# The first chunk of an eight-core hybrid layer: diagonals built on VectorE, the bias split on 16 partitions, the ternary weights made later, seven weight blocks staged through x's buffer

### Which function is being tuned?

```python
x = x + A(layernorm(x))        # h = A*h + x B^T (128 states); C h + x*D
x = x + FFN(layernorm(x))      # ternary weights times their scale
x = x + B(layernorm(x))
x = x + FFN(layernorm(x))

def A(x):    ...   # linear scan over 128 states, 4096 positions
def FFN(x, weight):
    scale = max(mean(abs(weight)), 1e-5)
    return einsum('bsi,oi->bso', x, clip(round(weight / scale), -1, 1) * scale)
def B(x):
    x_branch, z = split(x @ W_in)                  # 1024 -> 2 x 2048
    x_conv = silu(conv4(x_branch) + conv_b)        # 4 taps, depthwise
    dt_low, Bm, Cm = split(x_conv @ W_x)           # 64, 16, 16
    dt = sigmoid(dt_low @ W_dt + b_dt) * 0.099 + 0.001
    h = exp(dt * A) * h + dt * x_conv * Bm         # 2048 channels x 16 states
    y = (sum(h * Cm) + x_conv * D) * silu(z)
    return y @ W_out
```

### What does the change do?

The diagonals (dgm) are built by VectorE instead of GpSimd, from their place later in the order. The bias of the convolution is laid out on 16 partitions while it is split into three bf16 parts, which go to three rows of a scratch tensor and come back in one transfer (cbl). The ternary weights are made later in the order. The weight blocks are taken in the order 0 to 11; blocks 5 to 11 are all loaded into x's buffer (area X) and cast into one half of s_yg (dest 2). The shifts of all chunks are new.

```diff
-START = {'in': 1.6, 'in2': 1.8, 'wf': 1.7, 'dgm': 1.5, 'dgms': 0.4, 'dgs': 12.0, 'dqs': 31.5, 'tsum': 4.2, 'tgt': 8.0, 'tern': 9.0, 'wd': 16.875,
+START = {'in': 1.6, 'in2': 1.9, 'wf': 1.7, 'dgm': 14, 'dgms': 0.2, 'dgs': 12.0, 'dqs': 31.5, 'tsum': 3.0, 'tgt': 4, 'tern': 14, 'wd': 6.0,
         'wk': 23.875, 'ws': 1.15}
-ORD = [0, 1, 4, 5, 2, 6, 3, 7, 8, 9, 10, 11]
-LOAD = {0: 3.5, 1: 9.2, 2: 12.3, 3: 15.0, 4: 14.5, 5: 20.5, 6: 20.0, 7: 26.0, 8: 29.0, 9: 32.0, 10: 59.0, 11: 61.0}
-CAST = {0: 9.0, 1: 12.3, 4: 20.4, 5: 24.0, 2: 25.5, 6: 27.5, 3: 29.5, 7: 30.0, 8: 33.0, 9: 54.5, 10: 60.0, 11: 65.0}
-AREA = {0: 'V', 1: 'V', 2: 'A', 3: 'B', 4: 'V', 5: 'V', 6: 'V', 7: 'A', 8: 'B', 9: 'X', 10: 'X', 11: 'X'}
+ORD = [0, 1, 2, 3, 4, 5, 6, 7, 8, 9, 10, 11]
+LOAD = {0: 3.5, 1: 9.2, 2: 12.3, 3: 14.0, 4: 16.0, 5: 30.0, 6: 34.0, 7: 38.0, 8: 42.0, 9: 46.0, 10: 50.0, 11: 54.0}
+CAST = {0: 9.0, 1: 12.3, 2: 17.0, 3: 19.0, 4: 21.0, 5: 33.0, 6: 37.0, 7: 41.0, 8: 45.0, 9: 49.0, 10: 53.0, 11: 57.0}
+AREA = {0: "V", 1: "V", 2: "A", 3: "B", 4: "V", 5: "X", 6: "X", 7: "X", 8: "X", 9: "X", 10: "X", 11: "X"}
 DEST = {0: "0", 1: "1", 2: "0", 3: "1"}
-DEST.update({4: "D", 5: "D", 6: "D", 7: "D", 8: "D", 9: "0", 10: "2", 11: "0"})
+DEST.update({4: "D", 5: "2", 6: "2", 7: "2", 8: "2", 9: "2", 10: "2", 11: "2"})
...
-    cb_rest, cb_part = s_dts[DTR:DTR + 1, :], [s_cb[0:1, :], s_xc[DTR:DTR + 1, 3072:4096].bitcast(BF16), s_xc[DTR:DTR + 1, 8192:9216].bitcast(BF16)]
+    cb_rest, cb_part = s_dts[DTR:DTR + NJ, 0:128], [s_xc[DTR:DTR + NJ, 3072 + 64 * i:3136 + 64 * i].bitcast(BF16) for i in range(3)]
...
                     elif k == "cbd":
-                        sp.wait_ge(cbs, 3 + 2 * st[1])
-                        sp.dma_start(out=s_cb[1 + st[1]:2 + st[1], :], in_=cb_part[1 + st[1]]).then_inc(done_on, 16)
+                        sp.wait_ge(cbs, 1 + 2 * st[1])
+                        sp.dma_start(out=d_cb3[st[1]].rearrange("(j m) -> j m", j=NJ), in_=cb_part[st[1]]).then_inc(done_on, 16)
+                    elif k == "cbl":
+                        for i in range(3):
+                            sp.wait_ge(*after("cbd", i))
+                        sp.dma_start(out=s_cb, in_=d_cb3[:, :]).then_inc(done_on, 16)
...
-                    if k == "dgm":
-                        j = st[1]
-                        pool.wait_ge(ready, 1)
-                        for i in range(4):
-                            pool.tensor_scalar_mul(conv0[j // 8][:, 512 * (j % 8) + 128 * i:512 * (j % 8) + 128 * (i + 1)], s_ident[:, :],
-                                                   s_cw[:, 4 * j + i:4 * j + i + 1])
-                        pool.tensor_scalar_mul(s_xc[:, 4096 + 128 * j:4096 + 128 * (j + 1)], s_ident[:, :], s_Db[:, j:j + 1]).then_inc(sem[k], 1)
...
-                    if k == "tsum":
+                    if k == "dgm":
+                        j = st[1]
+                        v.wait_ge(ready, 1)
+                        for i in range(4):
+                            v.tensor_scalar_mul(conv0[j // 8][:, 512 * (j % 8) + 128 * i:512 * (j % 8) + 128 * (i + 1)], s_ident[:, :],
+                                                s_cw[:, 4 * j + i:4 * j + i + 1])
+                        v.tensor_scalar_mul(s_xc[:, 4096 + 128 * j:4096 + 128 * (j + 1)], s_ident[:, :], s_Db[:, j:j + 1]).then_inc(sem[k], 1)
```

More of the change, by code:

```diff
@@ new lines @@
+    "kYkRkKkDkCkEkCkEkCkEkCkEkHkGkHkIkIkBj8j+j9j5j+j9j4j9j8j4j5j4kukqknkokkkkkkkjkhkikfkdkekckbkbkYkXkmkkkfkZkYkZkckbkckckdkWkRkTkSkNkSkSkNkSkRkM"
+    "kOkAkAkBkCkCkBkDkEkEkCkGkDkHkEkIkGj+kBj-kCkEkGkGkIkHkIkLkKkKkLkMkEkAkCkBj8kBkAj8kBkAj7j9kCkDkBkEkDkEjIjIjIjMjOjSjUjzjzjzjzj1j1j3j5j5lNlOiRdQ"
+    "dRdSk+lJlSjulCkylClIlmhvhwjrkBkBkQj-j4kljpjikLjbjUjsjmjfihioiiijifiZiaiViPiRi4i3i4jIi8i+jejTjVjejTj4j8jyjzjxjvjzjtjvjsjrjvjpjrjojmjqjkjmjjji"
+    "jmjgjijfjejhjbjdjajZjdjajbjZjYjcjWjXjVjVjYjSjTjRjRjUjOjPjNjNjQjKjLjIjJjMjGjHjEjFjHjCjDjAjBjDi+i-i8i9i-i6i7i4i5i7iwixiujejcjYjUjQjMjIjEjAi8iy"
@@ new lines @@
+    "iliXiKh9hwhuhxhshmfrfShKg5g8g1gVgVd9fCfTfsfDg4gngrgkgKgJdke9fQe1e4gdgdgWgWhKgggMf6gAf3gAgJgIf+gEgHf9f+f9fwgAfsgAgFgDf5grgHfuf-gAgCf-f9gFgFfz"
+    "fpfsf3f-fhf4gAf3gAgFgagUgMf2gHf9gAf6gAgKgZgMfRfWf6gEgDf0gAfzf8f-gagUgBgff1f4gAf7gAgFgZgIfPfTfzf3gefygAfvf8gBgXgLfvgfgWf7gAgVf7gAgXgMgCfZfjfz"
+    "f6gef3gAf0f6f5gAf5fegbgSgOgAgKgAgFgJgEfIfLfxf0gVgDgAgCf+gBgvgdf-gbgIf7gAf7gAgFgigRfKfNf4f7gDfzgAfxgAgFgagUf-gWgOf5gAgTf7gAgUgMgLfDfEf3f-gnf0"
+    "gAfzf6f4gvgdeydDfCe4e9fGenfAeEflfoezc0fRfIfNfMesete7fFf0gXgYf+f-f9f4f3gjgbgLgAgHgAgFgigVfMfRfxfygef9gAf5gAgFgagif-gXgQf4gAgVf7gAgWgMgYfRfXf8"
@@ new lines @@
+    "f-gnf0gAfzf6f4gtgcf+gjgbgNgAgJgAgLghgQfBfCfxfygef-gAf+gAgHgagUf-gXgQf9gAf8f+gFgZgMfRfXgIgKgmf2gAf1f6f5gYgQf-gjgaf2gAgMf3gAgOgMgGfBfCfxfzgef7"
+    "gAf3gAgBgFf8gCgegVgFgAgCgAgGgJgEfcfefyf7gaf5gAf3f9gAgYgTgAgdgMf7gAf8gAgJgYgQfCfDf0f6gFf0gAfxgAgGgZgUf-gWgOf6gAgNf-gAgPgMgIfKfSf3f-gdf4gAf3gC"
+    "gDgJf8gQejfXfIfJfpfJfgeCfogBgQeXfyfkfxfyfTfUeafrf+f5f9gVgVggglf9gegWgHgAgEgAgIgIf9fSfbf4f+gef7gAf5f8gCgLgIf-gegPf4gAgCf7f9gFgFf-fRfXf1f6gGfz"
+    "gAfvgAgJf7f2f+gOgHf9gAf6gAgFgJgEfZfjf4f-gQf0gAfzgAgHgYgQf-gYgCf6gAf7gAgHgVgMfKfNf3f+gAf0gAfzgAgIgZgQf+gWgOf9gAgNf9gCgQgNgFfRfpf3f-gaf2gAf1gD"
@@ new lines @@
+    "gFgFf8fxgdgUgIgAgFgCgHgJgEfrfwf0f-gaf9gAf7f9gBgYgTf-gdgMf2gAf9gAgMgYgMf2f6f0f6gFf3gAf3gAgLgagVf+gWgOf7gAgMgJgAgPgPgLfzgFf+gCgdgGgAgFgCgEgagV"
+    "f3d-fxfmf5gFfngJgCgJgDf6dyf+f3f8f1fWgCf+gAf+gPgSf9f+f9gNf-gegWgHgAgHgAgFgagPf+gBf6f9gff-gAf9gAgjgTgCf-gYgRf8gAgNf7gAgOgKf0fmfzf8f-gff0gAfzgA"
+    "gMf3fzf+gcgTgOgAgPgAgCf-gCfpgPgKgMgMgHgAgEgAgQf+gCf-gKf9f7gAgLf+gMf6f8f6f+f3f-fygEgAgCf+gIf-fzf-fygDf-gAgCgCf8gEgBf3f3f-gAgFf-f6gAf4f+gCf3fu"
+    "f4gDf7f-gAf+gCgIf+f0ftf1f7f9f7f2gAf0gDgGf6fvfrf0ftf5gAf+f-gAf1frfXfaf0gCf4f1gAfzf+gCf8fwfVfwf9f0gAgCf2f9gFgFflfbfqf6f9f3ftgAfqgAgLf6f3gKfhgJ"
@@ new lines @@
+    "f7gBgDf8f9gAgGf-gKfTgMf9gDgDf2f4f+gDf+f5f9f9f+gVgUfkf9f0f+gAf9gAgGf6f+f0f4f3f-f6f2gAf1f9gEf+f0fWf0fvf+gAgCgDf9gFgFfrf+gCf4f6f-gEgAgFgAgSf6fx"
+    "fUgBf5gKgAgSgEgHgDf-gOgRgIgJf9gNgAgJf+gHgAgHfhf1fvgCgAgJgAgHf+gDgCgGgCgFf3gKgAgJgCgHgBgAfaf1gFgCgAgDgIgAgGgGf8gCgGgEgFgEgCgAf-f+gEf3f6fkgIf-"
+    "f+gAf8gCgIf+f7fzf5gBgDf+f0gAfygDgJf6f6fcf2fvf5gAf+gAgCf3f3fnfvgBgDf4f2gAfzgCgFf+fzfZfwf9f3gAgCf4f9gFgFfpfcftf6f-f5fwgAfugAgIf7f1f4fhgIf8gCgA"
+    "f8f9gHgKgFf5fSgVgGgLgFfzf0gNgNgFf4f-fwgKgGgKfngAf4f+gAf8gAgFf6gAfwf0f6f-f9f1gAf0f9gcf-f2faf3fvf4gAgCf7f9gFgFfrfXfqf0f5f-fzgAfwf+gQf8fxfUgCf5"
@@ new lines @@
+    "gMgAgTgEgJgCf7flgLgBgDf-gLgAgKgAgQgAgGfkgAfwgEgAgPgBgIf8gCgFgNgKgMf6gLgAgJgAgLgCgOfefzgFgDgAgEgNf+gGgEgLgEgMgEgLgBgGgAgDf+gDf3f-fkgIf-f+gAgA"
+    "f9gHf7gGf3f9gMgOf+f7gAf5f9gBf1gBfif3fvf3gAf-gAgJf6gGfxf7gKgNf2f5gAf3f+gGf3f-fYfuf6f5gAgRf-gBgTgHfzfsfxgLgOf3f6gAf8f8f+f1fuf6ftgPgBgHgFgTgUgP"
+    "gNgFf7fegegTgagVgPgTgbgZgRgAgHf7f8gIgFfogPf7gLgAgIf8gHf3gHgQgTgLgNf3gBgAgHgAgHf6f9fbf5f8f+gAgEgLf+gGgEgEf-gEgBgCfzgCgAf-gCgLf6gMfQfrf5f+gAf8"
+    "gAgJf6gHf1f3gHgLf2f0gAfygAgKgFgKfyfvfxf7gAf-f+gMgDgIftfzgLgOf-f4gAf3gAgJgGgNfagHgAf7gAgEf9f8gGgEgNftf0gIgPgJf3gAf2gAgFf+gFfMgMgDf9gAf6f9gEf4"
@@ new lines @@
+    "gHfsfxgMgVgFf4gAf3gEgKf6f+fOf+f4f2gAf6gDgFf6gIftf1gDgGf8fxgAfugAgIf6gDfrf+f4f1gAgNf7gAgQgNf3fnfsgEgGf5f9gAf+gDgHf6f2gBf7gdgNgSgQgagbgUgOgFgE"
+    "fsglgbgjgdgSgTgIgMgFf+gHf9f+f8f4frgRf-gIgAgFf-gCf8gJgRgUgMgOf5gCgAgFf8gBf0f+fkf7f6f9gAgCgCf9gFgFgMf+gBf+gAf4f8gAf5gCgIf6gMfefwf5f9gAf+gAgHf6"
+    "gSfwf0gDgHfyf7gAf5gAgGf-gQf0frfvf4gAf9f7f8f1gHfXfwgNgOf-f2gAf1gAgFf7gMfegHf-fygAgFfwf6gHf9gFfZfrgNgOf6fngAfjgAgHf6f8fSf5fxf+gAgBf+gEgBf5fffl"
+    "gKgNf1f6gAf6f+gFf9f0fNftfuf2gAgAf+gHf5f0fvf8f7f+f6f8gAf9gAgJgCf5flfygCf6gAgCf9f9gFgFfzfzf6f4gCf+f6gAf5gAgIf9f3f2f9gAf9gDgAgKgGgAgLgJgAgKgKga"
@@ new lines @@
+    "glgcgJgOgDgKgGgGgGgLgGgEgPf8f0flfmfngFfrgTgegng0gCf-gBf9gDgHgAgFgLgFgSgXf9gBgCgBf8gAf5gCgBgCf5gBfvgCf-gCf0f0fyfyeBd2dudnakad",
+    "gCfrgNgBgIgIfrf+gKgJgDgEfdgKf7gCgFfsf1gIgGgBf4f9gGgGgFgDgMgGf9f+gAf8gAgIf7f9fxf0f6gEgDf2gAf0f9gBf-f8fuf7f1f4gAgCf7f9gFgFgFfYfrf1f5gAfzgAfwgA"
+    "gFf6gDfWgCf6f9gAf6gAgIgFgKfYflf9gAf9fzgAfyf+gCgDgMfof2fvf6gAf+gAgGgAgLfKfNgDgGf+f2gAf0f+gEgCgOfjf3gIf4gAgEf8f8gGgCgNfSfbgKgLgFf0gAfyf+gCf3gC"
+    "fkgIgAf9gAf+f8f9f4f-fYfngMgOf-f2gAf0f9gAf4f1fcf3fwf1gAfzgAgFf6gBfcfqgCgFf1fqgAfngCgFgAgIfbftf2f4gAgCf7f9gFgFgAfefkgAgCf6fzgAfxf+gCf3gCf3fogU"
@@ new lines @@
+    "gEgKgGgHgIfrfygAf4fZgWgHgOgOgXgWfdfmf+gEgHf+f+f8f4fogDf7f9gAf6f+gAf2gFgTgVgNgOf+fzgAfxgAgGf6gHfcf3fwf0gAgEf7gBgGgGgBf4f6gFgGf0f0gAf6gAgKf6f3"
+    "fNfsf0gAgAgFgCgKgEf-fufwgGgJf1f+gAf8gAgHgEgCfmfufxf2gAgAgAgJgEf6fYfaf3gGf7f5gAf4gAgFgIgAfbf0gIf4gAgDgAf-gGgFf5fcfvgAgCgIf4gAf3gAgKgCf5fLgMgD"
+    "f9gAf9gCgIf+f1fcftf3gAgKf2gAf1gCgIgEf-fMgDf8f6gAgDf+gNgBf4fSfVf8gDgDgLgAgOgBgPgGf8fagHf+gIgAgAgOgDgOgNfwgIgMgGgIgGgKgAgHgAgKf6f1f-fDfwfhflgC"
+    "gVgWfxf2f-gBe0gIf+gLgFgLgLfzfwf+f5f9f9f+gigfftgKgCgFgAgEgAgIgBf8gJgMgJgNgFgFgAgEf-gCf6fwfof+f3f9gAgBgBf8gDgDfjf9gAf5f7f9f4gAf1gAgFf6fyfqf2f-"
@@ new lines @@
+    "f8gAf5gCgGgCgCfqftf+gBf3fwgAfvf+gCf-f4fsfvfsf6gAf8gAgLf9f5fQfSf7f9f7f1gAfzgCgGgAfyfffzgEf8gAgCf9f+gEgEfnfTfaf3gBgCf2gAf6gAgGf6fxfXgGf9f7gAf6"
```

(35 more changed lines are left out.)

163 lines of the change are left out of this document (40 added, 123 removed).

### What does the profiler show before the change?

How to read it: one execution, slowest core, us unless ns; L and a number is a source line. 1 busy time by engine, 2 the same in 40 slices (tenths; PEclk the granted TensorE clock), 3 DMA queues, 4 the chain that set the end, 5 groups by cost and what they waited for, 6 DMA issues and landing times.

```text
span 3824.6 us, 92272 instructions; the slowest of 8 cores (3803.2 to 3824.6 us)
## 1 busy us (share of the span) xinstructions
PE 3205.2 (84%) x22434; PEld 2394.9 (63%) x22434; DVE 3202.9 (84%) x3606; ACT 3112.9 (81%) x6435; POOL 3311.4 (87%) x1675
## 2 busy tenths in 40 slices
...
GB/s 216 249 209 149 134 206 158 160 191 146 216 152 172 174 195 189 143 190 156 215 158 179 175 165 209 148 176 171 205 185 153 187 143 221 151 176 203 143 138 86
DMA packets 348196, 668.75 MB, mean 175 GB/s; under 512 B 39009, under 2 KB 75105, under 8 KB 340705
## 3 DMA queue, kind: packets, MB, share of 16 engines
...
## 4 chain that ended last, share of the span: by engine, by line
PE 36%; issue 19%; POOL 13%; ACT 12%; DVE 11%; DMA 6%; SPq 1%; ACTq 1%; DVEq 1%; POOLq 0%
PE ps_y L966 9%; POOL s_ring L1248 8%; DVE s_ring L1381 7%; DMA s_ring<-bcr 4%; PE ps_s L941 4%; POOL s_ring L1240 3%; ACT s_v L1097 2%; ACT ps_s L1137 2%; PE ps_a L867 2%; ACT s_ring L1137 2%; PE ps_a L877 2%; PE ps_b L867 2%; PE ps_a L899 2%; ACT s_xln L1026 2%; DVE ps_s L1381 2%
## 5 line engine op out<-in xcount | busy, mean ns | idle before, releaser
L1248 POOL TENSOR_TENSOR s_ring<-s_ring 128x1024 f32<-128x1024 f32 x832 | 1957.4, 2365 | 219.8 <-DVE s_ring L1381 200.9
L966 PE MATMUL ps_y<-s_ident,s_ring 128*128 128x128 f32 x8192 | 1130.9, 288 | 266.2 <-POOL s_ring L1248 260.6
L1240 POOL TENSOR_TENSOR s_ring<-s_v,s_ring 128x1024 f32<-128x1024 f32 x512 | 1211.0, 2367 | 100.6 <-POOL s_ring L1248 45.4
L966 PEld LDWEIGHTS ps_y<-s_ident,s_ring 128*128 128x128 f32 x8192 | 974.6, 148 | 383.1 <-issue 359.2
L1381 DVE TENSOR_TENSOR_SCAN s_ring<-s_ring,s_Hcar,ps_s 128x512 f32<-128x512 f32 x896 | 1103.7, 1263 | 68.2 <-PE ps_s L941 62.9
L1097 ACT ACTIVATE s_v<-s_v,s_bt 128x256 f32<-128x256 f32 x2048 | 892.5, 501 | 93.6 <-PE ps_s L941 89.4
L1137 ACT ACTIVATE ps_s<-s_dt,s_Aneg 128x512 f32<-128x512 f32 x1024 | 694.0, 686 | 121.6 <-DVE s_ring L1396 70.6
L1381 DVE TENSOR_TENSOR_SCAN s_ring<-ps_s,s_Hcar,s_ring 128x512 f32<-128x512 f32 x560 | 696.5, 1267 | 64.9 <-ACT ps_s L1137 63.0
L1137 ACT ACTIVATE s_ring<-s_dt,s_Aneg 128x512 f32<-128x512 f32 x1024 | 693.5, 717 | 2.8 <-POOL s_ring L1248 2.6
L941 PE MATMUL ps_s<-s_ident,s_v 128*128 128x128 f32 x4096 | 610.1, 287 | 77.5 <-DVE s_ring L1381 68.8
L941 PEld LDWEIGHTS ps_s<-s_ident,s_v 128*128 128x128 f32 x4096 | 495.8, 148 | 166.0 <-issue 144.9
...
## 6 DMA issues: line engine op xcount, KB each, us to landing
...
s_winz<-win_t SPq DMA_DIRECT2D x128, 256.0 KB, 4.8
...
```

Source lines behind the costliest of these rows:

```text
L966: last = pe.matmul(yblock(tb, jj), ZT(s, jj)[:, 128 * tb:128 * (tb + 1)], s_ident[:, :], is_transpose=True, start=False, stop=(n == NST - ...
L1240: pool.tensor_tensor(W(s), pair(s_v[p % 2], 0), both(BB(bnum(c, p, n))), ALU.mult).then_inc(sem[k], 1)
L1248: pool.tensor_tensor(Z(s), W(s), both(CB(s)), ALU.mult).then_inc(sem[k], 1)
```

### What were the times without the change?

| | |
|---|---|
| time, median of 2 runs | 3812.55 us (3810.8 to 3814.3) |
| profiled execution | 3826.13 us |
| its span, slowest core | 3824.6 us |
| PE, DVE, ACT, POOL busy | 3205.2, 3202.9, 3112.9, 3311.4 us |
| POOL busy, share of the span | 87% |
| largest POOL groups: L1248 x832, L1240 x512 | 1957.4 us, 1211.0 us |
| median of the cores, die 0 and die 1 | 3820.9 us at clock 0.940, 3812.6 us at 0.947 |

### Faster or slower?

About level: a run takes 0.39% less time than it did.

The changed kernel takes 3811.61 us (median of 27 runs, 3786.37 to 4081.27), the kernel before, run beside it, 3829.94 us (26 runs, 3804.53 to 4070.77). Both medians contain executions in which the cores of a die ran at a lower clock; without them the ratio is 0.9961, with a 95% interval of 0.9949 to 0.9973. That is 14.9 us of 3812.55, about 3797.7 us: faster, and by half of what was forecast.

What follows compares the result with a forecast made beforehand. At the beginning nothing runs beside the first chunk, so its chain was taken as the time. Sum: 3812.55 - 37 (earlier norms) + 7 (two more casts) = 3782.6 us; predicted 3782 us, between 3752 and 3808 us.

Steps and rivals of the forecast that it cites:

- The wait of the first norm goes: Start of the first chunk: ScalarE's 34.19 us wait behind GpSimd's diagonals was to go, gaining about 30 us.
- VectorE's faster products: Start of the first chunk: 0.215 us per diagonal product, about 17 us for all 80, against 51.9 us on GpSimd.
- Seven more us ahead of the second norm: Ahead of the second norm: 3 us for the later ternary pass, 4 us for lighter queues of casts and bias.
- Two more casts in the first steps: First scan steps: two more weight casts on GpSimd were to cost 7 us, their transfers nothing.
- a DMA share of 0.63 over 200 us: First scan steps: the profile's DMA share, given as the reason to count nothing for the casts' transfers.
- each cast is paid in full: First scan steps: with GpSimd busy 186.91 of 200 us, every cast was to add its whole 3.60 us.
- The new shifts of the later chunks: Later chunks: the new shifts, called small, were counted at 0 us, with the range widened for them.
- The rival named: First 16 scan steps: load-cast-store chain outlasting them by over 30 us cancels the gain, about 3825 us; no separate chance given.

### Why was the prediction half right?

The forecast was 3782 us, 30.5 us faster; the timed ratio makes it 14.9 us. The direction held and the size did not: the forecast gain was twice the measured one.

Scans are numbered from 0 here, 32 for a pair of channel tiles and 256 for a chunk; times of stages are medians of the 8 cores in one profiled execution.

The main cause of the gain is that the small steps of the first norm no longer stand behind the diagonals in GpSimd's queue: with the diagonals given back to GpSimd, but behind that norm, the norm still came at 22.5 us for 54.6 before and the time was 0.9954 of the kernel before, against 0.9961 for the changed kernel. The main cause of the shortfall is that four late weight blocks are now loaded and stored during the first two pairs of scans: with their transfers cut to an eighth these pairs took 109.1 us, for 127.9 in the changed kernel and 111.4 before.

- **The wait of the first norm goes, 30 us.** Right: the norm comes 31.7 us earlier. I credited VectorE's faster products for part of it (17 us estimated for all 80, 21.8 measured). That was beside the point: with the diagonals back on GpSimd the kernel lost 1.7 us up to the first scan and nothing at the end.
- **Seven more us ahead of the second norm, 37 in all: 3 for the ternary pass put behind the first additions, 4 for lighter queues of casts and bias.** This is one of the two steps that failed. Of the 31.7 us, 22.1 were left at the second norm and 24.6 at the first scan, 12.4 short of 37. I looked only at the queue that the change relieves. VectorE's queue came next: its short scan waited behind the weights' sums, which wait for a landing at 36.3 us, and behind signs and bias. I had the bias the wrong way round: in the kernel before, signs and bias ran behind that scan (the bias at 91.6 us), and it is the change that put them ahead of it. The scan started 30.4 us after the first norm, for 12.7 us before. With that work moved behind the additions, the first scan came 8.8 us earlier. And the ternary pass, moved behind the additions, now runs beside the second norm's small steps on GpSimd and holds two of them up for 4.31 and 4.27 us; I had counted 3 us for that move.
- **Two more casts in the first steps, 7 us, and nothing for their transfers.** This is the other one. The count and the size of the casts were right: four for two, GpSimd busy 107.2 us for 100.2. Yet the first two pairs of scans grew by 16.5 us, as GpSimd also idles 20.6 us of them, 11.3 before. I read a DMA share of 0.63 over 200 us as room. It is a mean over later work too: the first two pairs alone move 30.5 MB at a share of 0.82, for 23.4 MB at 0.79 before. With the late casts made small, 3.2 us came back; with two destinations, so that no cast waits for the store just before it, 0.3 us; with the transfers made small, 18.8 us, and GpSimd was then busy 107.1 of 109.1 us. So "each cast is paid in full" did not hold either while the bytes were there: 12.6 us of cast time taken out gave back 3.2. That it would hold once they are gone is likely, but no run made both small.
- **The new shifts of the later chunks, 0.** Held for the chunks that run on their own: with the old shifts in the chunks 2 to 7 the four chunks from scan 768 took 1764.6 us, for 1763.8. But the shifts of those chunks can't be exchanged by themselves: with the old ones behind the new chunk 1, that chunk took 458.1 us for 441.7.
- **What the sum lacked.** Between the scans 64 and 256 the kernel before took 336.5 us, the changed one 328.7, and all runs made from it 327.8 to 329.1. These 7.8 us bring the 6.1 us at scan 64 to about the 13.3 at scan 256, and no term stood for them: without them the measured gain would be about 7 us, so that it came to half the forecast is partly luck. They arise between the scans 160 and 256, where by the tables chunk 1's heavy stage runs: 176.4 us before, 167.6 in the changed kernel and 167.2 to 167.7 in the others, with the small transfers too. The late blocks are not the reason, as their last cast stands before scan 64 in both kernels. The new shifts of the chunks 0 and 1 are the likeliest reason left, and I had counted new shifts at 0; but no run puts those back, and this stays open.
- **The rival named: all blocks go one by one through one buffer and one destination, and the first pair's output waits for the last store.** It did not cost the 30 us that it needed to undo the gain, but it pointed at the right place. ScalarE's copy of the first pair's output waited 1.0 us on core 5, and for TensorE and not for a store. Nor did the casts' own waits for stores set the price: with those taken out by a second destination the first two pairs took 127.6 us for 127.9. The price was the bytes themselves.

The Trainium skill, "SBUF — State Buffer", section "Who interferes with whom", says that a VectorE instruction with two inputs in SBUF contends with a GpSimd instruction that reads SBUF, and that the one that starts first keeps the shared ports for its whole length while the other blocks. This case's trace agrees: 4.31 us beside the ternary pass (4.44 us each, two inputs in SBUF) for what takes 0.19 us without it, and 3.51 us for a VectorE step of 16x128 elements that began 0.2 us after a 3.60 us cast on GpSimd, where its neighbours take 0.22 to 0.28 us.
